# A mixture-of-experts block: a sixth expert by one-hot products, part of the final sum on TensorE, and unused products among the index searches

### Which function is being tuned?

```python
x = x + _L0_conv_ref(_ln_c(x), L0_conv_V)
t = _to_tokens(x)                       # 4096 x 128
# _L0_ffn_ref on xf = _ln_t(t):
Sm = jax.nn.softmax(xf @ W_router + b_router, axis=-1)
G_ek, idx_ek = jax.lax.top_k(Sm.T, k)   # 32 experts, k = 128
up = einsum(tokens[idx_ek], W_up[group]) + b_up        # 341 wide
Eout = silu(up) @ W_down[expert] + b_down
y = zeros.at[idx_ek].add(G_ek[..., None] * Eout)
t = t + y
```

### What was edited?

Six experts instead of five are added by one-hot products, so that 26 are scattered. In three of the eight chunks TensorE turns the two accumulators one after the other into the same bank, and VectorE doesn't sum them; to that end each accumulator's load has a semaphore of its own. `ysum` shares its memory with `y0`. Beside each search from the fourth on, TensorE runs a 256 columns wide product that nobody reads.

```diff
-ON_PE = 5
+ON_PE = 6
 SCATTERED = E - ON_PE
 HOTS = 3
+UNUSED = 256
+DIRECT = 3
...
-            for g in range(CH):
-                v.wait_ge(s_y[g], 32)
+            for g in range(DIRECT, CH):
+                v.wait_ge(s_y0[g], 16)
+                v.wait_ge(s_y1[g], 16)
                 nc.vector.tensor_tensor(per_chunk(ysum, g), per_chunk(y0, g), per_chunk(y1, g), ALU.add).then_inc(s_ys, 1)
...
                 mm(find_bank(e), onehot[r, g, :], cum[r, g, 0:P + 1], start=True, stop=True).then_inc(s_find, 1)
+                if e >= 3:
+                    mm(PT[:, 1, 0:UNUSED], tri16, k16[:, 0:UNUSED], start=True, stop=True)
...
+            for g in range(DIRECT):
+                pe.wait_ge(s_y1[g], 16)
+                for u in range(TPC):
+                    mm(out_bank(g)[:, u * P:(u + 1) * P], y1[:, g * TPC + u, :], ident, start=False, stop=False)
             for g in range(CH):
-                pe.wait_ge(s_ys, g + 1)
+                if g < DIRECT:
+                    pe.wait_ge(s_y0[g], 16)
+                else:
+                    pe.wait_ge(s_ys, g - DIRECT + 1)
                 for u in range(TPC):
                     ins = mm(out_bank(g)[:, u * P:(u + 1) * P], ysum[:, g * TPC + u, :], ident, start=False, stop=(u == TPC - 1))
```

More of the change, by code:

```diff
@@ L362, in metaformer_block @@
         s_sc = [sem(f"scattered{i}") for i in range(2)]
-        s_y = [sem(f"y_loaded{g}") for g in range(CH)]
+        s_y0 = [sem(f"y0_loaded{g}") for g in range(CH)]
+        s_y1 = [sem(f"y1_loaded{g}") for g in range(CH)]
         s_ys = sem("y_summed")
@@ L432, in _ @@
             for g in range(CH):
-                sp.dma_start(per_chunk(y0, g), acc_v[0][g]).then_inc(s_y[g], 16)
+                sp.dma_start(per_chunk(y0, g), acc_v[0][g]).then_inc(s_y0[g], 16)
             for g in range(CH):
@@ L631, in _ @@
             for g in range(CH):
-                a.dma_start(per_chunk(y1, g), acc_v[1][g]).then_inc(s_y[g], 16)
+                a.dma_start(per_chunk(y1, g), acc_v[1][g]).then_inc(s_y1[g], 16)
             for g in range(CH):
```

### What does the profiler show before the change?

The page is one execution under the profiler, slowest core; times in us unless marked ns, Lnnn a source line. Parts: engine busy times, 40 slices in busy tenths (PEclk is TensorE's granted clock), DMA queues, the critical chain, the costliest instruction groups (busy, mean ns, idle before and its releaser), DMA issues.

```text
span 201.4 us, 2414 instructions
## 1 busy us (share of the span) xinstructions
PE 130.0 (65%) x670; PEld 85.8 (43%) x673; DVE 99.7 (49%) x409; ACT 80.9 (40%) x290; POOL 107.3 (53%) x119
## 2 busy tenths in 40 slices
PE   1999965604116351014402599999999859999992
PEld 1558854502004120002202365777666634444592
DVE  2464999964784992200000011258392992971800
ACT  3266999355991772114100235434554000000062
POOL 2028579896340277777774055757878577700000
PEclk9999998585555555555755579999999999999999
DMA  4999999998754242222222013333424334399767
GB/s 98 298 336 305 291 291 204 314 385 254 197 176 138 102 171 68 65 65 65 65 66 64 0 13 26 27 29 26 39 28 42 25 28 38 27 231 342 277 180 236
DMA packets 33662, 28.37 MB, mean 141 GB/s; under 512 B 6832, under 2 KB 27376, under 8 KB 33520
## 3 DMA queue, kind: packets, MB, share of 16 engines
q1 hardware_dynamic: 26785, 21.70, 37.2%
q0 software_dynamic: 5424, 4.39, 15.5%
q10 hardware_dynamic: 1440, 2.13, 3.3%
HBM read 17.53 MB, written 10.68 MB: 140 GB/s over the span
## 4 chain that ended last, share of the span: by engine, by line
PE 46%; DVE 17%; POOL 12%; issue 10%; another core or an unknown queue 8%; ACT 4%; DMA 2%; SPq 0%; POOLq 0%; DVEq 0%; ACTq 0%
PE PZ L1172 6%; PE PZ L1150 6%; PE PT L1136 6%; PE PM L1136 5%; POOL rs L467 4%; PE PT L1172 3%; PE PM L1172 3%; DVE junk L916 3%; PE PM L1150 3%; POOL rs L460 3%; PE PT L983 2%; DVE wdn L928 2%; POOL act L473 2%; PE PZ L1177 2%
## 5 line engine op out<-in xcount | busy, mean ns | idle before, releaser
L506 POOL DMA_INDIRECT acc<-X,idx x27 | 42.1, 1559 | 25.2 <-DVE X L958 12.9
L497 POOL DMA_INDIRECT xg<-token_rows,idx x32 | 30.6, 957 | 20.4 <-DVE idx L918 11.6
L928 DVE TENSOR_SCALAR_CACHE_REDUCE wdn<-wide,slot_token 128x1024 bf16<-128x1024 f16 x20 | 25.0, 1272 | 3.9 <-PE PZ L1172 3.9
L1136 PE MATMUL PM<-xgT,wup 128*128 128x512 f32 (+3 forms) x26 | 13.9, 619 | 13.8 <-issue 11.6
L958 DVE TENSOR_SCALAR X<-PZ,xg 128x128 f32<-128x128 f32 x22 | 7.6, 349 | 27.0 <-PE PZ L1150 27.0
L1031 PE MATMUL PZ<-stage_w,X 128*128 128x192 f32 x64 | 15.9, 405 | 6.5 <-DVE act L757 6.0
L1113 PE MATMUL PZ<-cum,onehot 32*128 32x129 f16 x32 | 6.5, 266 | 20.4 <-DVE idx L913 13.7
L1150 PE MATMUL PZ<-wdn,act 128*128 128x128 f32 x132 | 18.7, 290 | 1.0 <-DVE X L958 1.0
L1150 PEld LDWEIGHTS PZ<-wdn,act 128*128 128x128 f32 x132 | 17.2, 204 | 2.1 <-DVE X L958 1.4
L635 ACT ACTIVATE X<-PZ 128x512 f32<-128x512 f32 x4 | 2.4, 597 | 36.7 <-PE PZ L1177 36.7
L1031 PEld LDWEIGHTS PZ<-stage_w,X 128*128 128x128 f32 x64 | 13.2, 235 | 8.4 <-DVE act L757 7.6
(11 more groups left out here) (178 smaller groups left out, 281.5 us busy)
## 6 DMA issues: line engine op xcount, KB each, us to landing
X<-in_x SPq DMA_DIRECT2D x8, 256.0 KB, 5.3
acc<-zero SPq DMA_DIRECT2D x4, 512.0 KB, 6.1
acc<-x SPq DMA_DIRECT2D x8, 256.0 KB, 5.0
token_rows<-xf SPq DMA_DIRECT2D x8, 256.0 KB, 2.3
xf<-acc ACTq DMA_DIRECT2D x8, 256.0 KB, 5.4
x<-acc SPq DMA_DIRECT2D x8, 256.0 KB, 7.7
out<-X SPq DMA_DIRECT2D x8, 256.0 KB, 2.5
wup<-in_L_ffn_W_up SPq DMA_DIRECT2D x1, 1364.0 KB, 8.3
```

What stands on the lines that cost most here:

```text
L497: nc.gpsimd.indirect_dma_start(out=xg[:, e, :], out_offset=None, in_=rows[:, :], in_offset=bass.IndirectOffsetOnAxis(ap=idx[:, e:e + 1], a ...
L506: nc.gpsimd.indirect_dma_start(out=acc[i][:, :], out_offset=bass.IndirectOffsetOnAxis(ap=idx[:, e:e + 1], axis=0), in_=eo[:, e, :], in_off ...
L928: nc.vector.tensor_scalar(hot(k)[:, r], columns[:, r], slot_token[:, k:k + 1], None, ALU.is_equal, ALU.add, accum_out=found_in[:, k * HOT_ ...
L1136: mm(dst, wup[:, e0 // PER, f0:f0 + fn], xgT[:, k % 2, 0:n * P], start=True, stop=True).then_inc(s_up, 1)
```

### What were the times without the change?

| what | value |
|---|---|
| time, median of 3 runs | 203.3 us (203.06 to 205.36) |
| the profiled execution's own time | 203.25 us |
| its span | 201.4 us |
| busy: TensorE, VectorE, ScalarE, GpSimd | 130.0, 99.7, 80.9, 107.3 us |
| 70 to 75 us: VectorE busy, TensorE busy | 4.65, 2.58 us |
| granted TensorE clock, 70 to 98 us; 110 to 116; from 120 | 0.50; 0.50; 1.00 (0.98 after 190) |
| scatters (L506) | 27, 1.56 us of GpSimd each |

### What was expected?

The prediction took TensorE's chain of one-hot products and turns to set the end: 203.3 + 5.2 + 2.7 + 0.4 = 211.6 us, taken as 211.2 for a small clock gain, range 206.5 to 213.5 us in 8 of 10 cases.

### Faster or slower?

New time over old: 1.0522, so slower.

| what | before | after |
|---|---|---|
| time, median of 10 runs | 203.18 us (201.37 to 206.94) | 215.35 us (211.09 to 216.38) |
| ratio | | 1.0522 (1.0449 to 1.0596) |
| the profiled execution's own time | 203.25 us | 212.68 us |
| its span | 201.4 us | 210.6 us |
| busy: TensorE, VectorE, ScalarE, GpSimd | 130.0, 99.7, 80.9, 107.3 us | 144.8, 104.0, 81.3, 105.8 us |

The kernel became 5.2% slower, 10.6 us of 203.18. The profiled execution is one of the shorter ones; its span grew by 9.2 us.

What follows compares the result with a forecast made beforehand.

Steps and rivals of the forecast that it cites:

- The sixth expert: One-hot products at TensorE's end: 24 more products at 0.215 us each, +5.2 us, with nothing to hide behind.
- The direct chunks: Turns at TensorE's end: adding both accumulators of three chunks there gives twelve more float32 turns, +2.7 us.
- The earlier end of the scatters: Scatters: one expert less ends them about 2 us sooner, but TensorE's final chain doesn't wait for them, so no gain.
- The wider split: VectorE ahead of the one-hot products: last operation from 0.42 to 0.56 us, four such steps, TensorE starts 0.4 us later.
- the small gain of the clock: Whole kernel: the summed 211.6 us was taken as 211.2 for a small gain of the clock.
- The clock, the step that failed first: One-hot products at the end: added products priced at 0.215 us each, the rate before the change; no slowdown counted.
- The unused products, the step that failed second: Among the searches: VectorE is busy 4.65 of 5 us, TensorE 2.58, so they cost about nothing there.

### Why was the prediction wrong?

The forecast was 211.2 us with a range up to 213.5; measured were 215.35 us, beyond that range, and a ratio of 1.0522. The direction was right, and so was the main cause: TensorE is the last engine to finish, and everything added to its back-to-back work at the end lengthens the kernel. What was wrong is the size. Two terms were missing from the sum: a fall of the clock, which I hadn't considered, and the cost of the unused products, which I had argued away.

**The sixth expert, right in its own cost.** I had put 24 more products at 5.2 us, from 0.215 us for each product of the kernel before. With the sixth expert and a clock that held, 144 products took 31.02 us, against 25.84 us for 120: 5.2 us. With the sixth expert put back to a scatter, the changed kernel took 209.03 us, 2.3% above the kernel before instead of 5.2%. The Trainium skill's page "TensorE: Matmul & The Clock Gate" gives 215.7 ns from one product of 512 columns to the next at the full clock (section "Wait — 56ns, not 53.3ns?"), and this trace agrees with 0.215 us.

**The direct chunks, right.** Three chunks of 0.89 us on TensorE were 2.7 us; the trace after shows 1.78 + 0.89 us for them. Without them the changed kernel took 212.47 us, 3.8% above the kernel before instead of 5.2%, with intervals that overlap.

**The earlier end of the scatters, right.** It brought nothing: VectorE's sums were ready at 189.6 us, TensorE came to its first turn at 197.18.

**The wider split, right, and hidden by another gain.** I had added 0.4 us because VectorE splits the results of three experts instead of two ahead of the products. In the trace that step takes 1.95 us instead of 1.53, and TensorE's pause behind its last down product 2.29 us instead of 1.89. The products began 0.4 us earlier even so, because the last down product had ended at 162.18 us instead of 162.97: for the experts the clock had come back to 1.00 at 114.2 us instead of 118.6. This is the small gain of the clock that I had taken off the sum; in other traces of kernels with the unused products it came as late as 120.8.

**The clock, the step that failed first.** I had priced every product at the end at the full clock, without a reason. But TensorE waits for VectorE between the last down products and behind them, and in the profiled execution the granted clock fell from 1.00 to 0.50 (1.2 GHz) 0.9 us after the one-hot products had begun, until about 169 us. The 144 products took 32.7 us instead of 31.0: 1.7 us. With nine products that nobody reads added in these pauses the clock stayed at 1.00, in the one trace that there is. So the pauses seem to take part in the fall, but they don't explain it alone: the kernels with five experts have almost the same ones, 1.89 to 1.95 us ahead of the products, and kept the clock. Nor is the long pause needed: with six experts and without the unused products the clock fell at 161.9 us, ahead of that pause, behind pauses of 0.53 us at most. The same page of the Trainium skill says "the default state is throttled, and activity releases the throttle" (section "What's actually happening"); this trace agrees at the end of the kernel, with a clock that came back while the products ran. Among the searches it doesn't: there TensorE was busy for the whole of 69 to 79 us, and the clock stayed at 0.50. The measurement decides.

The clock fell in all four traces with six experts and no added products, and in none of the three with five. Why five experts escape it stays open, and so few traces leave room for chance. The wider split isn't the reason: with the short one it fell too.

**The unused products, the step that failed second.** I had said that they "cost about nothing" among the searches, since VectorE was busy for 4.65 of 5 us and TensorE for 2.58. TensorE's share had room, but not for this: by the trace after, each unused product adds 0.33 us to a search's 0.22 us on TensorE, and a search had taken 0.40 us before, at VectorE's pace. So TensorE set the pace at 0.55 us. I should have added 14 times 0.33 us to the 2.58 us; that is 7.2 us of work in 5. The cost grew from there: two searches fewer were started when the slow stretch beside the gathers began, and the last search came at 107.14 us instead of 91.70. Most of this was made up later, since the last gather came only 4.7 us later and fewer pauses followed. Alone in the kernel before, the unused products cost 1.3% (0.2% to 2.4%), and the one-hot products started 2.2 us later. Nor did they give a higher clock where they stand: it was 0.50 through the searches of both kernels.

**Main cause.** The kernel is slower because TensorE, whose work sets the end, got 5.2 us of one-hot products and 2.7 us of turns more, and ran the first of the products at half the clock for another 1.7 us. The sum 5.2 + 2.7 + 1.7 = 9.6 us less 0.4 us for an earlier start is the 9.2 us by which the span grew. The 2 us or so of the unused products come on top in most of the traces: the five traces of kernels with them start the one-hot products at 164.47, 166.41, 166.77, 166.78 and 167.02 us, and a sixth at 169.40, against 164.86 and 165.03 without. In the same order of these six, the clock came back for the experts at 114.2, 116.5, 115.5, 118.6, 120.1 and 120.8 us, so most of this spread seems to be made there; no run tests it. The trace of the changed kernel happens to be the earliest of these, which fits a median 2.7 us above its profiled time.

What the engines wait for in the slow stretch beside the gathers, and why a pause lets one search pass instead of two, no run here shows.

### What carries over to other kernels?

Before moving work to an engine, see whether it is the one that finishes last: here 7.9 us went to TensorE, and nothing on its path was relieved by the scatter and the additions that fell away. An engine that looks half idle is judged by time per step and not by its share: add the new work to each step and compare it with the step of the engine that sets the pace. And price a run of products that starts behind idle time also at the lower clock.

### What was not expected of the hardware?

- At a granted clock of 0.50 an unused 128x256 product beside a search took 0.33 us of TensorE's chain (0.40 us as one instruction), a search 0.22 us.
- TensorE was busy for 10.00 of 10 us from 69 to 79 us, with searches and unused products in turn, and the granted clock stayed at 0.50. Nine unused products of 512 columns in the pauses near 160 to 166 us went with a clock that stayed at 1.00.
- The granted clock fell to 0.50 at 161.9 us in a kernel whose TensorE had paused for at most 0.53 us at a time since 130 us.
- While the gathers ran, engines stood idle for up to 9.1 us at a time with nothing named that they waited for. A pause of the gathers isn't what ends this: in the changed kernel GpSimd issued none from 102 to 106 us, and VectorE and ScalarE resumed at 105.4 and 106.1 us; in the kernel before they resumed at 100.7 and 99.3 us, with a gather every 1.25 us.
- The changed kernel's 29 unused products run between 67.6 and 107.7 us. In six traces of kernels with them the work near 165 us started 0.4 us earlier to 4.5 us later than in the kernel before.
